# Transformer block on one core: the values of eight heads in 512-column products, side jobs in another order, v's bias term on GpSimd

## The edit

- A v job now makes the values of eight heads for one block of 128 tokens, as three products of 512 columns, where it made those of four heads for both blocks as six products of 256 columns. There are four v jobs in a batch as before.
- The job table is spread anew: the pair `qk 6` moves to step 1, `v 2` and `v 3` are both in step 2.
- ScalarE no longer copies the transposed input to `xnT`; VectorE does, from PSUM, after the first head of step 3, and `xnT_lo` is made from PSUM and `xnT_hi`. The bank is free when the copy to `xnT` is done.
- The term of v's bias in the output bias was eight products of one column on TensorE. Now GpSimd multiplies `wo` with the bias and adds the pairs up in three halvings, and TensorE makes one product with ones, a step later.
- Two of twelve warm-up products go; the high parts of the second chunk of weights are cast by ScalarE instead of VectorE.
- In the last steps, VectorE makes `attnT_lo` of one group before the last work of the channel mix, and TensorE waits for the last two pairs one by one.

```diff
--- before.py
+++ after.py
@@ -23,16 +23,20 @@
 
 STEPS = 4
 GROUP = HEADS // STEPS
-GROUP_COLS = GROUP * D
 PAIRS_PER = GROUP // 2
 
-WARM_UP = 12
+WARM_UP = 10
 START, LAST = -4, 2 * STEPS - 2
 
 
+
+V_HEADS = HEADS // 2
+V_COLS = V_HEADS * D
+
+
 JOBS = ((("qk", 2), ("qk", 3), ("v", 0), ("v", 1)),
-        (("qk", 4), ("qk", 5), ("v", 2), ("mix_rk",)),
-        (("qk", 6), ("qk", 7), ("v", 3), ("xT",)),
+        (("qk", 4), ("qk", 5), ("qk", 6), ("mix_rk",)),
+        (("qk", 7), ("v", 2), ("v", 3), ("xT",)),
         (("qk", 0), ("qk", 1), ("mix_v",)))
 AHEAD = {(2, "xT"), (3, "qk")}
 KINDS = ("mix_rk", "mix_v", "qk", "v", "xT")
@@ -78,6 +82,9 @@
 
     def groups(self):
         return self.count(STEPS, self.t + 1)
+
+    def values(self):
+        return self.count(STEPS, 2 * (self.t // 2 + 1))
 
     def copies(self, k):
         of = DVE_HEADS if k in DVE_HEADS else ACT_HEADS
@@ -132,6 +139,8 @@
         rsqrt_exp = sb("rsqrt_exp", [P, QB])
         eps = sb("eps", [P, QB])
         clear = sb("clear", [P, GROUP + 1])
+        ones = sb("ones", [P, 1])
+        wo_bias = sb("wo_bias", [P, PAIRS, E])
 
         x_in = sb("x_in", [P, QB, E])
         stats = sb("stats", [P, QB, 6])
@@ -183,6 +192,7 @@
         consts_ready = sem("consts_ready")
         hi_ready = [sem(f"hi_ready{n}") for n in range(len(CHUNKS))]
         weights_split = [sem(f"weights_split{n}") for n in range(len(CHUNKS))]
+        v_bias_terms = sem("v_bias_terms")
         v_bias_done = sem("v_bias_done")
         bo_done = sem("bo_done")
 
@@ -222,10 +232,10 @@
         out_done = sem("out_done")
         y_done = sem("y_done")
 
-        side_free = {"xT": xnT_hi_done, "qk": qk_ready, "v": v_ready, "mix_rk": relu_done, "mix_v": gated_done}
+        side_free = {"xT": xnT_done, "qk": qk_ready, "v": v_ready, "mix_rk": relu_done, "mix_v": gated_done}
 
         block = ctx.enter_context(nc.Block())
-        WEIGHT_LOADS, CONSTS = 4, 5
+        WEIGHT_LOADS, CONSTS = 4, 6
 
         def wait(eng, signal, n):
             if not isinstance(n, int) or n > 0:
@@ -289,6 +299,7 @@
             pool.memset(xnT[:, 0:1], 0.0).then_inc(mask_parts, 1)
             pool.memset(rsqrt_exp[:], -0.5).then_inc(consts_ready, 1)
             pool.memset(eps[:], EPS).then_inc(consts_ready, 1)
+            pool.memset(ones[:], 1.0).then_inc(consts_ready, 1)
             pool.wait_ge(mask_parts, 3)
             pool.affine_select(out=ident[:], in_=ident[:], compare_op=ALU.not_equal, fill=1.0, base=0,
                                pattern=[[-1, P]], channel_multiplier=1).then_inc(consts_ready, 1)
@@ -337,6 +348,16 @@
                 norm_head(s, 1)
                 if s.number() in (-1, 0):
                     split_weights(len(CHUNKS) - 1 + s.number())
+                if s.number() == 1:
+
+                    pool.wait_ge(weights_in, 16 * WEIGHT_LOADS)
+                    pool.wait_ge(bias_in, 16)
+                    pool.tensor_tensor(wo_bias[:], wo[:], bias[:, 2, :].unsqueeze(2).to_broadcast([P, PAIRS, E]),
+                                       ALU.mult).then_inc(v_bias_terms, 1)
+                    for n, pairs in enumerate((PAIRS // 2, PAIRS // 4, PAIRS // 8)):
+                        pool.wait_ge(v_bias_terms, n + 1)
+                        pool.tensor_tensor(wo_bias[:, 0:pairs, :], wo_bias[:, 0:pairs, :],
+                                           wo_bias[:, pairs:2 * pairs, :], ALU.add).then_inc(v_bias_terms, 1)
                 if s.number() == 2:
                     pool.wait_ge(wo_hi_done, 1)
                     pool.tensor_tensor(wo_parts[1][:], wo[:], wo_parts[0][:].bitcast(F32),
@@ -379,16 +400,15 @@
                     split_product(out[:, 0:TOKENS], [w[:, pair, :] for w in wq], acts)
                     mm = split_product(out[:, TOKENS:2 * TOKENS], [w[:, pair, :] for w in wk], acts)
                 elif kind == "v":
-                    group = what[0]
+                    half, b = what[0] // QB, what[0] % QB
+                    heads = slice(half * V_HEADS, (half + 1) * V_HEADS)
                     if s.number() is not None and s.number() < STEPS:
-                        pe.wait_ge(weights_split[chunk_of((group + 1) * GROUP - 1)], 3)
+                        for c in range(chunk_of(heads.start), chunk_of(heads.stop - 1) + 1):
+                            pe.wait_ge(weights_split[c], 3)
                     wait(pe, xnT_split, s.count(1, 1))
-                    heads = slice(group * GROUP, (group + 1) * GROUP)
-                    for b in range(QB):
-                        block_tokens = slice(b * P, (b + 1) * P)
-                        mm = split_product(out[:, b * GROUP_COLS:(b + 1) * GROUP_COLS],
-                                           (xnT_hi[:, block_tokens], xnT_lo[:, block_tokens]),
-                                           [w[:, heads, :] for w in wv])
+                    block_tokens = slice(b * P, (b + 1) * P)
+                    mm = split_product(out[:], (xnT_hi[:, block_tokens], xnT_lo[:, block_tokens]),
+                                       [w[:, heads, :] for w in wv])
                 elif kind == "mix_rk":
                     wait(pe, mix_done, s.count(1, 1))
                     if s.number() is not None and s.number() < STEPS:
@@ -431,9 +451,6 @@
                 u = s.back(3)
                 if u.batch():
                     wait(pe, attnT_split, u.groups())
-                    if u.number() == BATCHES * STEPS - 1:
-
-                        pe.wait_ge(attnT_split, u.groups() + PAIRS_PER - 1)
                     if u.number() is not None and u.number() == 0:
                         pe.wait_ge(wo_split, 1)
                     if u.t == 0:
@@ -443,6 +460,9 @@
                     for j in range(PAIRS_PER):
                         pair = PAIRS_PER * u.t + j
                         cols = slice(j * TOKENS, (j + 1) * TOKENS)
+                        if j and u.number() == BATCHES * STEPS - 1:
+
+                            pe.wait_ge(attnT_split, u.groups() + j)
                         mm = split_product(ps_out[:, 0:TOKENS], [w[:, pair, :] for w in wo_parts],
                                            [a[:, u.t % 2, cols] for a in (attnT_hi, attnT_lo)],
                                            first=pair == 0, last=pair == PAIRS - 1)
@@ -463,7 +483,7 @@
                 if u.batch():
                     for k in (DVE_HEADS[-1], ACT_HEADS[-1]):
                         wait(pe, copied(k), u.copies(k))
-                    wait(pe, v_ready, u.groups())
+                    wait(pe, v_ready, u.values())
                     wait(pe, attnT_split, u.back(1).groups())
                     for j in range(PAIRS_PER):
                         mm = pv_pair(u, j, out, j * TOKENS)
@@ -480,13 +500,9 @@
                 for k in range(GROUP):
                     turn_head(s, k)
                 side_work(s, 3)
-                if s.number() == 1:
-                    pe.wait_ge(weights_in, 16 * WEIGHT_LOADS)
-                    pe.wait_ge(bias_in, 16)
-                    for p in range(PAIRS):
-                        mm = pe.matmul(ps_out[:, 0:1], wo[:, p, :], bias[:, 2, p:p + 1],
-                                       start=(p == 0), stop=(p == PAIRS - 1))
-                    mm.then_inc(v_bias_done, 1)
+                if s.number() == 2:
+                    pe.wait_ge(v_bias_terms, 4)
+                    pe.matmul(ps_out[:, 0:1], wo_bias[:, 0, :], ones[:], start=True, stop=True).then_inc(v_bias_done, 1)
                 pv_work(s)
 
             def drain(s, s1, s2, s3):
@@ -497,7 +513,7 @@
                     score_pair(s, j)
                 for k in (DVE_HEADS[-1], ACT_HEADS[-1]):
                     pe.wait_ge(copied(k), u.copies(k))
-                pe.wait_ge(v_ready, u2.groups())
+                pe.wait_ge(v_ready, u2.values())
                 pe.wait_ge(qk_ready, s.count(PAIRS, PAIRS))
                 for j in range(PAIRS_PER):
                     mm = pv_pair(u, j, ps_side[1], j * TOKENS)
@@ -552,16 +568,12 @@
                         last = act.activation(qk[:, p, cols], out[:, cols], ACT.Identity, bias=bias[:, n, p:p + 1])
                     last.then_inc(qk_ready, 1)
                 elif kind == "v":
-                    group = what[0]
-                    wait(act, pv_done, s.count(STEPS, group + 1 - STEPS))
-                    act.copy(v[:, :, group * GROUP_COLS:(group + 1) * GROUP_COLS],
-                             out[:].rearrange("p (b c) -> p b c", b=QB)).then_inc(v_ready, 1)
+                    half, b = what[0] // QB, what[0] % QB
+
+                    wait(act, pv_done, s.count(STEPS, 2 * (half + 1) - STEPS))
+                    act.copy(v[:, b, half * V_COLS:(half + 1) * V_COLS], out[:]).then_inc(v_ready, 1)
                 elif kind == "xT":
-                    wait(act, mix_done, s.count(1, 1))
                     wait(act, xnT_split, s.count(1, 1))
-                    if s.number() is not None and s.number() < 0:
```

(26 more changed lines are left out.)

## The program it belongs to

```python
xn = layernorm(x)                                     # (16, 256, 128)
# attention
q, k, v = split(einsum("bse,ehd->bshd", xn, qkv_w) + qkv_b)
logits = einsum("bqhd,bkhd->bhqk", q, k) / sqrt(64)
probs = softmax(where(causal, logits, very_negative))
attn = einsum("bhqk,bkhd->bqhd", probs, v)
a = einsum("bqhd,hde->bqe", attn, out_w) + out_b
# channel mix; x_prev is xn moved on by one token
xr, xk = mu_r * xn + (1 - mu_r) * x_prev, mu_k * xn + (1 - mu_k) * x_prev
f = sigmoid(xr @ W_r.T) * (square(relu(xk @ W_k.T)) @ W_v.T)
out = x + a + f
```

## The kernel as it stood

| | before |
|---|---|
| median of 3 runs | 512.04 us (512.03 to 512.28) |
| the profiled execution | 512.31 us, span 510.5 us |
| granted TensorE clock, mean | 1.00 |
| busy: PE, weight loads, DVE, ACT, POOL | 99%, 87%, 84%, 85%, 33% |
| chain that ended last: PE, ACT, DVE | 95%, 2%, 2% |
| one batch in the steady part (201.79 to 232.66 us) | 30.87 us: PE busy 30.87, DVE 26.30, ACT 26.99, POOL 9.85 |
| its four steps, from step 1 to the next batch's step 0 | 8.16, 7.53, 7.02, 8.16 us |
| DVE busy in those steps | 6.74, 6.16, 6.32, 7.08 us |

### Profiler output for the unedited kernel

One profiled execution on the slowest core, in us unless ns is written; L12 is line 12 of the kernel. 1 busy time (PEld: TensorE's weight loads), 2 busy tenths in 40 slices (PEclk: granted clock), 3 DMA queues, 4 the chain that ended last, 5 costly groups with the idle time before them and its releaser, 6 DMA issues.

```text
span 510.5 us, 16592 instructions
## 1 busy us (share of the span) xinstructions
PE 503.2 (99%) x4520; PEld 441.9 (87%) x4520; DVE 428.2 (84%) x2266; ACT 435.8 (85%) x1543; POOL 169.1 (33%) x346
## 2 busy tenths in 40 slices
PE   7999999999999999999999999999999999999997
PEld 7888898898898888888898888988988888988986
DVE  5798898898888988887988988988888888888876
ACT  3988988988988988988988888988889889889884
POOL 5552323323233332323323332332423323233221
PEclk9999999999999999999999999999999999999999
DMA  7000010101001010010100001010010100100000
GB/s 212 13 1 3 3 32 0 31 0 30 1 0 31 0 31 0 0 31 0 31 0 12 19 0 31 0 31 0 0 31 0 31 0 0 31 0 21 3 22 11
DMA packets 11599, 8.78 MB, mean 17 GB/s; under 512 B 1472, under 2 KB 11072, under 8 KB 11584
## 3 DMA queue, kind: packets, MB, share of 16 engines
q1 hardware_dynamic: 11008, 8.59, 5.6%
q10 hardware_dynamic: 576, 0.01, 0.1%
HBM read 6.50 MB, written 2.10 MB: 17 GB/s over the span
## 4 chain that ended last, share of the span: by engine, by line
PE 95%; ACT 2%; DVE 2%; issue 1%; POOL 0%; DVEq 0%; POOLq 0%
PE ps_side L357 28%; PE ps_head L413 18%; PE ps_attn L457 17%; PE ps_head L427 16%; PE ps_out L357 9%; PE ps_side L396 1%; PE ps_side L397 1%; ACT probs L577 1%; PE ps_side L400 1%; PE ps_attn L351 1%; PE ps_side L372 1%; ACT qk L552 1%; DVE scores L658 0%; PE ps_out L487 0%; ACT v L557 0%
## 5 line engine op out<-in xcount | busy, mean ns | idle before, releaser
L577 ACT ACTIVATE probs<-scores,neg_top 128x128 f32<-128x128 f32 (+1 forms) x512 | 229.4, 454 | 58.8 <-DVE neg_top L658 58.8
L317 POOL TENSOR_TENSOR probs<-probs,inv_total 128x128 f32<-128x128 f32 (+1 forms) x256 | 124.9, 509 | 297.5 <-DVE inv_total L668 297.5
L658 DVE CUSTOM_DVE_ANT_0 scores<-ps_head,mask 128x128 f32<-128x128 f32 (+1 forms) x512 | 156.9, 353 | 38.9 <-issue 38.8
L552 ACT ACTIVATE qk<-ps_side,bias 128x256 f32<-128x256 f32 x256 | 105.0, 462 | 1.9 <-PE ps_side L357 1.9
L684 DVE COPY probsT<-ps_head 128x384 f32<-128x384 f32 x191 | 97.4, 550 | 7.7 <-PE ps_head L427 4.4
L413 PE MATMUL ps_head<-qk 64*128 64x256 f32 (+1 forms) x1024 | 101.1, 337 | 0.3 <-ACT qk L552 0.3
L577 ACT ACTIVATION_READ_ACCUMULATOR probs<-scores,neg_top 128x1 f32 x512 | 100.4, 196 | 0.0
L413 PEld LDWEIGHTS ps_head<-qk 64*128 64x128 f32 x1024 | 83.2, 187 | 16.8 <-issue 10.4
L457 PE MATMUL ps_attn<-probsT,v 128*64 128x256 f32 x992 | 94.3, 332 | 0.1
L427 PE MATMUL ps_head<-ident,probs 128*128 128x128 f32 x768 | 94.3, 272 | 0.0
L457 PEld LDWEIGHTS ps_attn<-probsT,v 128*64 128x64 f32 x992 | 61.4, 136 | 30.4 <-issue 9.8
(11 more groups left out here) (92 smaller groups left out, 844.2 us busy)
## 6 DMA issues: line engine op xcount, KB each, us to landing
x_in<-x SPq DMA_DIRECT2D x16, 128.0 KB, 2.2
x_res<-xT SPq DMA_DIRECT2D x16, 128.0 KB, 2.3
outT<-y SPq DMA_DIRECT2D x16, 128.0 KB, 1.8
wqkv<-qkv_w SPq DMA_DIRECT2D x4, 384.0 KB, 5.8
wo<-out_w SPq DMA_DIRECT2D x1, 512.0 KB, 6.7
mix_wr<-w_r SPq DMA_DIRECT2D x1, 64.0 KB, 6.2
mix_wk<-w_k SPq DMA_DIRECT2D x1, 64.0 KB, 5.8
mix_wv<-w_v SPq DMA_DIRECT2D x1, 64.0 KB, 5.6
```

Of the source, the lines that this page charges most:

```text
L317: last = pool.tensor_tensor(block_probs, block_probs, inv_total[:, k, b:b + 1].to_broadcast([P, width]), ALU.mult)
L552: last = act.activation(qk[:, p, cols], out[:, cols], ACT.Identity, bias=bias[:, n, p:p + 1])
L577: last = act.activation(probs[:, s.t % 2, k, cols], scores[:, k, cols], ACT.Exp, bias=neg_top[:, k, b:b + 1], scale=-1.0, accum_out=total[ ...
L658: last = dve.tensor_tensor_reduce(scores[:, k, cols], ps_head[k][:, cols], mask[:, cols], -D ** -0.5, HIGHEST, ALU.add, ALU.min, neg_top[: ...
```

## Measured

Run time went up by 1.1%.

The changed kernel takes 517.75 us (median of 5 runs, 517.62 to 518.16) where the kernel before takes 512.04 us (5 runs beside them): the ratio is 1.0108, with a 95% interval of 1.0094 to 1.0122. It is slower by 1.1%; the prediction was 507.0 us, faster by 1%.

A forecast was written before the change was run, and what follows sets the result against it. The prediction took TensorE to bound the kernel and summed 2.8 us in the steady part, 1.9 in the front and 0.3 at the end to 5.0, so 507.0 us, range 505.2 to 509.2.

The forecast's parts named there:

- TensorE bounds the steady part, so work put on VectorE in its idle time is free: Steady part: TensorE busy throughout a 30.87 us batch; VectorE's added copy, about 0.4 us, fits the 7.02 us step, busy 6.32.
- one deadline, that of the PSUM bank which the copy holds: Shortest step: VectorE's copy must end before TensorE wants side bank 1, estimated only 0.2 us later.
- its way to a slower kernel: Copy holds bank 1 too long, 0.4 us in 15 batches; GpSimd delays front normalising 1 us; about 514 us, slower chance 0.03.
- A 512-column float32r product saves the fixed cost of one of two 256-column ones, 2.8 us in all: Steady part, v jobs: 0.215 to 0.224 us per product, job 0.65 to 0.67 instead of 0.71; 64 jobs give 2.8 us.
- the lower bound: v jobs: 0.215 us per 512-column product, from a two-pass float32 product of 256 columns taking 0.43 us.
- The front gains 1.9 us: Front: shorter start and dropped bias products save 1.9 us, not 2.9, because ScalarE then sets the pace.
- 1.2 us on the way to the first scores: Front: fewer warm-up passes, the 0.37 us copy off xnT_lo's path and weight casts off VectorE give 1.2 us.
- the rest of its 1.9 us (once it says 1.8): Front: 1.69 us of bias products go, but ScalarE's exponentials and qk copy limit the total; that release moves 1.8 us.
- GpSimd's own later work: Front, slower case: GpSimd's four bias operations, 4.5 us, hold up normalising by 1 us more.
- Two fewer warm-up products are 0.9 us less: Front: four of 24 warm-up passes go, about 0.9 us of 5.49.
- The end gives 0.3 us: End: TensorE waits 0.29 us for the last attnT_lo; its first pair now runs in that wait, saving 0.3 us.

## Looking back

### Why the prediction was wrong

**The main cause.** The kernel takes 517.75 us instead of 512.04 mainly because VectorE now copies the transposed input to SBUF in the shortest of a batch's four steps (step 3), ahead of attnT_lo, the low part of the attention result, and TensorE waits for attnT_lo before it can project. With that copy alone put into the kernel before, it took 516.81 us, and that step went from 7.02 to 7.34 us; with the same copy and attnT_lo made right behind it, one place earlier in VectorE's program, the step was 7.02 us again and the time 511.04 us. It is the place in the queue, not the amount of work: VectorE's busy time in the step, 6.71 us after the change, is still below the step's length. In the changed kernel this costs 0.30 us in each of 15 batches, 4.4 us. With the copy back on ScalarE in the changed kernel, these batches took 5.0 us less in the profiled execution, but its front took 2.3 longer, with the granted clock at 0.50 in two stretches, and the median fell only to 516.03 us; what spread those runs from 513.2 to 516.5 us stays open. The second cause is in the front, 1.15 us: GpSimd's products for v's bias hold up VectorE (below).

Point by point:

- *TensorE bounds the steady part, so work put on VectorE in its idle time is free.* The first half was right for the kernel before. The second is the step that failed. The prediction compared VectorE's busy time with the length of the step (6.32 of 7.02 us) and then looked at one deadline, that of the PSUM bank which the copy holds. That deadline was met: the copy ended at 222.28 us, and the next job of the bank started at 222.65 in the stream, unhindered. It estimated 0.2 us between the two; it was 0.37. The deadline behind it wasn't looked at. VectorE works in a fixed order, and attnT_lo, which TensorE wants some 0.7 us after that, moved with everything behind the copy: it ended at 223.52 us, wanted at about 223.37, and some 0.3 us went by before TensorE's stream ran again. Before the change it was ready 0.15 us ahead of its reader, and the copy put it back by 0.33. The sum of work was within the step, and the one result with the least slack was late. The prediction named VectorE's copy in the shortest step as its way to a slower kernel, at 0.4 us in each batch, nearly the size that came, but by the bank or by too much work, and gave it a chance of 0.03.
- *A 512-column float32r product saves the fixed cost of one of two 256-column ones, 2.8 us in all.* Wrong: it takes 0.233 us between starts where one of 256 takes 0.118, nearly twice; the forecast had 0.215 to 0.224. Of the 0.011 us beside the 0.107 of streaming, about 0.003 is fixed (twice 0.118 less 0.233), and the rest grows with the columns. A pass of a float32 product of 256 columns (0.215 us), from which the lower bound was taken, was no guide to a float32r one. With the larger v jobs and the new job table alone the kernel took 511.65 us, ratio 0.9990 (0.9979 to 1.0001), and a batch 30.83 instead of 30.87 us: about 0.5 us instead of 2.8, too little for the medians to show.
- *The front gains 1.9 us.* It lost 1.15 us. The forecast put 1.2 us on the way to the first scores. They began at 9.62 us, against 10.49 before, and at 9.23 with the bias products back on TensorE. But part of this is how fast the warm-up ran: with the same twelve warm-up products and the same way to the first scores, the kernel with the v jobs alone had them at 9.92 us. With the transposes at 6.39 us in both, the copy on VectorE with attnT_lo moved up began them 0.51 us earlier than the kernel before: that much the shorter way gives.
  Behind the first scores, the forecast let the bias products give the rest of its 1.9 us (once it says 1.8). Without them step 1 of the first batch took 7.09 us instead of 8.19: 1.1 of their 1.7 us came, and TensorE then waited 0.49 us for a copy by ScalarE. What turned the gain round are GpSimd's operations for v's bias. The prediction charged them to GpSimd's own later work; their cost is to VectorE. Beside the 1,024-column product and the halvings, two operations of VectorE on SBUF took 3.04 us; without them, 0.59. Through VectorE's order that delayed the maxima, then ScalarE's exponentials and its copy of a qk job, and TensorE stood idle 2.53 us for that copy, against 0.24 with the bias back on TensorE. The scores of step 2 of the first batch began at 23.52 us in the changed kernel and in the one with the bias on TensorE, and those of step 3 9.70 us later with GpSimd's operations, 7.28 without them: 2.4 us, for the 1.1 saved in step 1. The Trainium skill, SBUF — State Buffer, section "SBUF: two separate sides", states that VectorE and GpSimd share a pair of ports, and that a GpSimd instruction, or a VectorE one that uses both ports or has two inputs in SBUF, holds it whole while the other side is fully blocked. This trace agrees: the first large product of GpSimd ran from 22.59 to 24.48 us and VectorE's first operation ended at 24.57; the next product ended at 25.84 and VectorE's second operation at 25.93.
- *Two fewer warm-up products are 0.9 us less* (part of the 1.2). The transposes began at 5.89 instead of 6.39 us, 0.5 earlier, and couldn't begin much sooner, as TensorE then waited 0.66 us for the normalised input. The granted clock fell to 0.50 from 7.9 to 11.4 us: 256-column products took 0.214 us between starts, not 0.118, and step 0 took 6.81 us instead of 6.10. With twelve the clock held in that stretch and the median was 517.11 us. The count alone doesn't settle it: with ten, and the bias on TensorE, a profiled execution kept 1.00 throughout. And one run of the changed kernel with a mean clock of 1.00 took 517.77 us, as long as the others, whose mean was 0.997; why stays open.
- *The end gives 0.3 us.* Right in size: from the last scores to the end it is 15.2 us instead of 15.6, and the wait of 0.29 us for the last attnT_lo is gone. The order of the last steps was not run alone; the casts of the second chunk of weights weren't either.

The terms that were measured add up: 1.15 in the front, 4.44 in the steady part and -0.4 at the end are the 5.2 us between the spans (510.5 and 515.7).

### What to carry to other kernels

When work moves to an engine that has idle time, don't compare sums. Go down that engine's program behind the new instruction, note for each result when its reader wants it, and take the least slack; here it was 0.15 us, and with the copy alone, moving that result up ahead of the second head gave back 5.8 us (516.81 and 511.04). Before a fixed cost per instruction is read from a row, two sizes of the same type are needed. When two profiled executions are compared in the front, look first at whether the warm-up took as long in both. And large GpSimd operations are to be timed for a moment in which VectorE has no work on SBUF with someone waiting for it.

### What the runs showed of the hardware

- float32r products cost by the column, with a fixed part of about 0.003 us: 0.118 us for 256 columns and 0.233 for 512, 0.46 ns a column at a granted clock of 1.00, where 2.4 GHz would make 0.42. The Trainium skill, TensorE: Matmul & The Clock Gate, section "Back-to-back issue gap", has N / 2.4 + 2.5 ns for an isolated warm matmul, 216 ns for 512 columns, and about 131 ns measured for one of 512 columns in a stream with weight loads; in this stream of float32r products it is 233 ns, and the measurement decides.
- Two VectorE operations of 128 columns (0.34 us each) took 3.04 us beside GpSimd products of 1,024 and 512 columns.
- The same 24 warm-up passes took 5.49, 4.98, 5.13, 4.47 and 5.49 us in five profiled executions of kernels that begin alike.
- In the changed kernel TensorE ended its warm-up at 5.23 us and was idle for 0.66 and 1.01 us around two short transposes, and its granted clock was 0.50 from 7.9 to 11.4 us. With the bias products on TensorE it ended its warm-up at 5.74, was idle for 1.06 us behind the transposes, and the clock stayed at 1.00.
- Behind the wait of 2.5 us in step 2 the granted clock fell to 0.50 in two of three profiled executions (29.6 to 33.0 us with twelve warm-up products, 31.4 to 34.8 with the copy back on ScalarE), and step 2 took 11.3 us in these two and 9.70 in the third.
